# Six of sixteen input blocks of an attention kernel turned by DMA instead of TensorE, and the first projections reordered

## The edit

Blocks 10 to 15 take the path of the second sequence: split in rows on ScalarE and GpSimd into four pairs of buffers, and turned by DMA. GpSimd takes the offset of block 1 ahead of the split of the weights of V. On TensorE the second K comes directly behind its Q, and half of V comes ahead of the third and the fourth Q; VectorE and ScalarE take their reads in the order that follows. The diff, without its hunk headers and with less context:

```diff
+DMAT = 10
+    parts_at = [nc.lookup_mloc(t).addr for t in (xio_t, G[1], xin[4], xin[5])]
...
-    INVERSE = [(4, 1), (5, 1)] + [(b, 2) for b in range(6, 30, 2)] + [(30, 1), (31, 1)]
+    INVERSE = [(4, 1), (5, 1), (6, 2), (8, 2)] + [(b, 1) for b in range(10, 14)] + [(b, 2) for b in range(14, 30, 2)] + [
+        (30, 1), (31, 1)]
     def wait_xT(e, b):
-        if b < NTB:
+        if b < DMAT:
             e.wait_ge(v_xl, b + 1)
+        elif b < NTB:
+            e.wait_ge(t_y[parts(b)], 32 * ((b - DMAT) // 4 + 1))
+    def parts(b):
+        return (b - DMAT) % 4 if b < NTB else 2 + b % 2
+    def part_no(b):
+        return b - DMAT + 1
     def load_beside(e, b):
-        if b < NTB + 4:
-            e.wait_ge(p_tx, b - 3)
-        else:
-            e.wait_ge(g_xl, b - NTB - 3)
+        e.wait_ge(g_xl, part_no(b - 4))
@@ sync_program
         def x_transposes(b):
-            e.wait_ge(g_xl, b - NTB + 1)
-            e.wait_ge(p_f, 2 * (b - NTB) + 2)
+            e.wait_ge(g_xl, part_no(b))
+            if b >= NTB:
+                e.wait_ge(p_f, 2 * (b - NTB) + 2)
...
-        for b in range(NTB, NTB + 4):
-            load_beside(e, b)
+        x_transposes(10)
+        x_transposes(11)
+        for b in range(12, NTB):
+            x_transposes(b)
+            load_beside(e, b + 4)
@@ tensor_program
         xa_transposes(1)
-        x_transposes(10)
-        x_transposes(11)
         k_proj(1)
+        v_and_xa(2, 0, 0)
+        v_and_xa(2, 0, 1)
         q_proj(2)
-        x_transposes(12)
-        x_transposes(13)
-        for i in range(2):
-            for j in range(2):
-                v_and_xa(2, i, j)
-        x_transposes(14)
-        x_transposes(15)
+        v_and_xa(2, 1, 0)
+        v_and_xa(2, 1, 1)
         k_proj(2)
         xa_transposes(2)
         e.wait_ge(v_kmax, 1)
...
-        q_proj(3)
+        v_and_xa(3, 0, 0)
+        v_and_xa(3, 0, 1)
         e.wait_ge(v_sc, 1)
...
-        for i in range(2):
-            for j in range(2):
-                v_and_xa(3, i, j)
+        q_proj(3)
+        v_and_xa(3, 1, 0)
+        v_and_xa(3, 1, 1)
         k_proj(3)
@@ vector_program
         xa_copy(1)
-        x_low(10)
-        x_low(11)
         stats(14)
         stats(15)
         k_low(1)
         kernel_max(0)
...
+        va_low(2, 0)
         kernel_max(1)
         q_low(2)
-        x_low(12)
-        x_low(13)
         kernel_max(2)
-        va_low(2, 0)
+        kernel_max(3)
         va_low(2, 1)
-        x_low(14)
-        x_low(15)
-        kernel_max(3)
...
+        va_low(3, 0)
         e.wait_ge(p_kb, 1)
         e.tensor_copy(invsc[:, :], PS[:, 0:3]).then_inc(v_is, 1)
-        q_low(3)
         e.wait_ge(v_is, 1)
         stacked_b()
-        va_low(3, 0)
+        q_low(3)
         va_low(3, 1)
@@ scalar_program
         normalize(9)
+        x_high(10)
         va_high(1, 1)
         xT_high(8)
         xT_high(9)
-        normalize(10)
-        normalize(11)
+        x_high(11)
         q_high(1)
-        xT_high(10)
-        xT_high(11)
-        normalize(12)
-        normalize(13)
+        x_high(12)
+        x_high(13)
         k_high(1)
         e.dma_start(b_st[:, :], lbst_hbm[:, :]).then_inc(ld_b, 16)
+        va_high(2, 0)
+        x_high(14)
+        x_high(15)
         q_high(2)
-        xT_high(12)
-        xT_high(13)
-        normalize(14)
-        normalize(15)
-        va_high(2, 0)
         va_high(2, 1)
-        xT_high(14)
-        xT_high(15)
         k_high(2)
...
@@ gpsimd_program
+        offset(1)
         e.wait_ge(ld_va, 16)
         e.tensor_copy(va_h[:, :], va_st).then_inc(g_vah, 1)
...
-        offset(1)
...
-        for b in range(6, NTB, 2):
-            inverse(b)
+        inverse(6)
+        inverse(8)
+        inverse(10)
+        inverse(11)
+        x_low(10)
+        inverse(12)
+        x_low(11)
+        inverse(13)
+        x_low(12)
+        x_low(13)
+        inverse(14)
+        x_low(14)
+        x_low(15)
```

## The program it belongs to

```python
# x: (16, 2048, 1024) f32; w_q, w_k, w_v: (1024, 128); w_o: (128, 1024); kernel: (1024, 1024); rank 16
xn = _layernorm(x)
q, k, v = xn @ w_q, xn @ w_k, xn @ w_v
A = softmax(q @ k.T / sqrt(128))
s = ((A @ v) * head_dim_mask) @ w_o
w = clip(round(kernel / scale), -8, 7) * scale      # scale = max(abs(kernel)) / 7
g = silu(xn @ w + bias + (xn @ a) @ b)
y = x + s * g
```

## Where the time went without the edit

| | |
|---|---|
| time before, median | 621.35 us |
| lowest of the runs | 620.43 us |
| profiled execution: its own time | 623.12 us |
| its span on the slowest core (cores: 616.9 to 621.5) | 621.5 us |
| TensorE busy (share of the span) | 596.8 us (96%) |
| VectorE, ScalarE, GpSimd busy | 382.2, 280.9, 176.1 us |
| idle TensorE on the first 175 us, all waits | 10.1 + 7.6 + 1.1 us |
| GpSimd busy from 40 to 60 us and from 60 to 80 us | 4.18 and 7.32 us |

### Profiler output for the unedited kernel

One profiled execution on the slowest core, in us unless ns is written; L12 is line 12 of the kernel. 1 busy time (PEld: TensorE's weight loads), 2 busy tenths in 40 slices (PEclk: granted clock), 3 DMA queues, 4 the chain that ended last, 5 costly groups with the idle time before them and its releaser, 6 DMA issues.

```text
span 621.5 us, 13000 instructions; the slowest of 8 cores (616.9 to 621.5 us)
## 1 busy us (share of the span) xinstructions
PE 596.8 (96%) x4563; PEld 358.1 (58%) x4563; DVE 382.2 (61%) x606; ACT 280.9 (45%) x435; POOL 176.1 (28%) x209
## 2 busy tenths in 40 slices
PE   1799999999999999999999999999999999999996
PEld 1797656465555555565557666455555565555563
DVE  2687956766767677666754411466566665666564
ACT  2566526655355465553554521334443433334440
POOL 1732307133322434243244820001221111111203
PEclk9999999999999999999999999999999999999999
DMA  7894320569989999999897760185657767775566
GB/s 222 277 317 138 102 69 2 114 150 192 215 188 195 236 172 236 193 191 220 184 211 193 157 82 1 27 172 143 136 136 169 156 153 160 153 162 137 136 153 186
DMA packets 184430, 99.99 MB, mean 161 GB/s; under 512 B 170800, under 2 KB 170800, under 8 KB 183856
## 3 DMA queue, kind: packets, MB, share of 16 engines
q1 hardware_dynamic: 182064, 91.58, 65.5%
q10 hardware_dynamic: 2304, 7.60, 4.4%
HBM read 40.44 MB, written 16.78 MB: 92 GB/s over the span
## 4 chain that ended last, share of the span: by engine, by line
PE 95%; DMA 2%; DVE 1%; issue 0%; POOL 0%; ACT 0%; SPq 0%; DVEq 0%; ACTq 0%; POOLq 0%
PE W L461 18%; PE W L460 18%; PE W L482 4%; PE W L484 4%; PE W L483 4%; PE PS L441 4%; PE PS L442 4%; PE PS L440 4%; PE W L408 3%; PE W L409 3%; PE W L410 3%; PE PS L345 2%; PE W L353 2%; PE W L357 2%; PE W L355 2%; PE PS L353 2%
## 5 line engine op out<-in xcount | busy, mean ns | idle before, releaser
L460 PE MATMUL W<-q_sb,xTh 128*128 128x512 bf16 x512 | 194.0, 379 | 0.0
L461 PE MATMUL W<-q_sb,xTl 128*128 128x512 bf16 x512 | 194.0, 379 | 0.0
L1107 POOL TENSOR_TENSOR xio<-G,xio 128x1024 f32<-128x1024 f32 x31 | 73.1, 2357 | 304.4 <-DVE G L661 288.0
L935 ACT ACTIVATE A_sb<-PS,nmax 128x1024 f32<-128x1024 f32 x64 | 70.7, 1111 | 127.0 <-DVE nmax L688 127.0
L700 DVE TENSOR_TENSOR Al<-A_sb,Ah 128x1024 bf16<-128x1024 f32 x64 | 83.9, 1349 | 55.4 <-ACT Ah L911 55.4
L685 DVE TENSOR_REDUCE nm<-PS 128x1 f32<-128x1024 f32 x64 | 78.0, 1223 | 19.0 <-PE PS L442 17.1
L460 PEld LDWEIGHTS W<-q_sb,xTh 128*128 128x128 bf16 x512 | 50.1, 98 | 60.3
L461 PEld LDWEIGHTS W<-q_sb,xTl 128*128 128x128 bf16 x512 | 50.1, 98 | 60.3
L484 PE MATMUL W<-ATl,Vh 128*128 128x128 bf16 x496 | 84.7, 219 | 0.0
L483 PE MATMUL W<-ATh,Vl 128*128 128x128 bf16 x496 | 84.7, 219 | 0.0
L482 PE MATMUL W<-ATh,Vh 128*128 128x128 bf16 x496 | 84.7, 219 | 0.0
(11 more groups left out here) (147 smaller groups left out, 952.7 us busy)
## 6 DMA issues: line engine op xcount, KB each, us to landing
xio<-x SPq DMA_DIRECT2D x32, 512.0 KB, 4.2
y<-xio SPq DMA_DIRECT2D x31, 512.0 KB, 3.1
xin<-x SPq DMA_DIRECT2D x20, 512.0 KB, 5.6
xin<-x ACTq DMA_DIRECT2D x12, 512.0 KB, 4.4
arena<-kern SPq DMA_DIRECT2D x4, 1024.0 KB, 9.5
ATh<-Ah SPq DMA_TRANSPOSE x64, 3.8
ATl<-Al SPq DMA_TRANSPOSE x64, 3.7
xio<-va SPq DMA_DIRECT2D x1, 576.0 KB, 12.2
```

What stands on the lines that cost most here:

```text
L460: e.matmul(ps, xT_chunk(xTh, c, b), mv_, start=c == 0, stop=False)
L461: e.matmul(ps, xT_chunk(xTl, c, b), mv_, start=False, stop=False)
L935: e.activation(A_sb[:, h * 1024:(h + 1) * 1024], PS[:, h * 1024:(h + 1) * 1024], Act.Exp, bias=nmax[:, i:i + 1], scale=1.0, accum_out=asum ...
L1107: e.tensor_tensor(xio[b % 2], G[b % 2][:, :], xio[b % 2], Alu.add).then_inc(g_out, 1)
```

## On the chip

New time over old: 1.0096, so slower.

The changed kernel takes 626.96 us (median) against 621.34 us of the kernel before: ratio 1.0096, 95% interval 1.0070 to 1.0122 (here and below, the ratio leaves out executions in which the cores of one or both dies ran at a visibly lower clock, so that it is not quite the quotient of the medians). It is slower by about 6 us, where 1.5 us less had been forecast.

A forecast was written before the change was run, and what follows sets the result against it. The prediction took TensorE to bound the kernel, with its 5.25 us of saved work turning into idle time. It summed 621.35 - 0.7 (offset) - 0.8 (earlier attention) to about 619.8 us, between 616 and 624.

The forecast's parts named there:

- a gain of 0.7: At the start: block 1's offset no longer queues behind the weight split; about 0.7 us kept of that.
- a gain of 0.8 us: Between the projections and attention: attention begins only some 0.5 to 1 us earlier, entered in the sum as 0.8 us.
- TensorE's saved 5.25 us: Six fp32 block transposes leave TensorE, at most 5.25 us; this work turns into idle time.
- the serial chain: GpSimd and ScalarE steps for blocks 12 to 15, each waiting its turn; third Q evicted at about 80 us.
- one wait, at xa: Transposes of xa for group 2 start near 86 us, as before; TensorE, ahead by up to 5 us, waits there.
- the strongest way to the other side: Late DMA transposes of block 11 and gaps lowering TensorE's clock lose some 3 us, 624.5 us; no chance of its own.
- the DMA transposes might come late for the third Q: Block 11's DMA transposes land late for the third Q; with the clock's fall, some 3 us lost; no separate chance.
- attention keeps its pace: Attention itself, after the projections, runs at the same pace as before; no term in the sum.
- its own strongest rival: At the third Q and in new gaps: late transposes of block 11 plus a falling clock, 624.5 us; no separate chance.

## Looking back

### Why the prediction was wrong

The main cause of the measured loss of about 6 us is the move of one small operation: block 1's offset (0.26 us on GpSimd), taken ahead of the split of V's weights, costs about 3 us by itself where a gain of 0.7 had been forecast. The rest is that the six transposes taken from TensorE gave nothing back: the stage in which they stood became 1.3 us longer on the median core, where a gain of 0.8 us had been forecast, and the cores spread more. The first Q below is that of blocks 0 to 3, the fourth that of blocks 12 to 15; xa of the third group (blocks 8 to 11) stands between the third and the fourth.

- **That 0.7 us would be gained from taking the offset of block 1 ahead of the split of V's weights: wrong, and the largest error.** This move costs about 3 us: made by itself in the kernel before it gives 623.97 us against 620.98 (ratio 1.0044), and undone in the changed kernel it gives 623.73 us instead of 626.96. On core 7 GpSimd, which had begun V's split at 10.5 us, now stands still for ScalarE's deviation of block 1 until 11.6; block 2's offset, behind both splits, comes 1.0 us later; TensorE turns block 1 2.2 us earlier and then waits for block 2, and its granted clock is 0.50 between 24 and 28 us where it had been 1.00. Over the eight cores TensorE reaches full speed for good at a median of 27 us instead of 21, and the matmuls ahead of the first Q take 12.2 us instead of 9.7, while the idle time among and before them doesn't grow (14.6 us against 15.2). The step was read from the one profiled core, where V's weights came 2.1 us behind ScalarE's deviation (14.3 against 12.2 us), so that the offset would have held nothing up; on five of the other seven they came 0.3 to 1.5 us ahead of it. The sum also had no term for a TensorE that starts earlier and then has a gap.

- **That TensorE's saved 5.25 us (three pairs of f32 block transposes at 1.75 us) would turn into idle time: right.** In the changed kernel the third Q waits 2.5 to 3.8 us for the DMA on every core, and xa of the third group starts at 86.1 us on the median core, later than the 82.8 of the kernel before, though six transposes are gone ahead of it. On the profiled core the serial chain came within a microsecond of what was forecast (third Q read at 80.2, low half of V at 85.9, xa at 86.6 us); part of that is luck, as the profiled core before was itself about 3.5 us later than the median core and the changed kernel's late start made its second Q begin at the same 54 us. The forecast had one wait, at xa. Three stand in a row, for block 11, for xa and for block 15, and shortening one moved it to the next: with the offset put back, the loads behind the transposes and block 11's low half drawn ahead on GpSimd, the wait stood at xa with 4.8 us; with two kernel maxima drawn ahead on VectorE as well, it stood at the fourth Q with 3.6 to 4.7. The cause is that the six blocks' inverses, row copies (`x_high`), low halves (`x_low`) and transposes pass one after another through GpSimd, ScalarE and SP's queue, so that even then the fourth Q couldn't start sooner than 35.4 us behind the second (median core).

- **That attention would begin 0.8 us earlier because the waits cost no more than the work saved: wrong.** The clock had been named only as the strongest way to the other side, with 3 us. On the profiled core the granted clock was 0.51 behind a wait of 2.4 us for xa, and half of V's fourth group took 4.4 us instead of 3.1. The waits and the clock together take back 6.6 us on the median core where 5.25 were saved, 1.3 us net. The Trainium skill, "TensorE: Matmul & The Clock Gate", Part 1, states that the array is at 1.2 GHz when it has idled and at 2.4 GHz when it is kept busy; the trace agrees in part. Matmuls of 512 columns took 501 ns on average behind a wait of 3.8 us (in a run with the offset put back and the maxima drawn ahead) against 379 otherwise, but the profiled core's third Q, behind a wait of 2.8 us, ran at 1.00.

- **That the DMA transposes might come late for the third Q: right, and they also came late for the fourth.** The third Q waits longer (median 2.8 us, against 0.6 at the fourth), but later work hides part of that wait, because xa starts about 32.5 us behind the second Q either way. The waits of up to about 2 us at the fourth Q have only attention behind them. In SP's queue the loads of blocks 16 to 18 stand between the transposes; on the slowest core block 15's low half landed 6.46 us after its issue and the fourth Q began at 93.7 us. With the four loads behind all transposes and the offset put back the kernel took 621.88 us, 2 us less than with the offset put back alone, though the profiles don't show by which wait. That leaves 0.13% over the kernel before.

- **That attention keeps its pace: right,** 494.0 us before and after.

The range, up to 624 us, would just have held the kernel without the moved offset (623.73 us), but not for the reason of the forecast, which lay below the kernel before. Its upper end also lay below the 624.5 us that the prediction gave for its own strongest rival.

What stays open: the first loss is time at a low clock, as the idle time ahead of the first Q doesn't grow, but no run held the clock up by itself, nor kept V's split early with block 1 early too. The new order of the projections and the inverses taken for one block at a time were never run apart from the transposes, so that their shares aren't known.

### What to carry to other kernels

Work taken from the busiest engine only counts where what replaces it comes in time: follow the replacement's own chain (here statistics, inverse, normalisation, row copy, low half, transposes in one queue) to the point at which the busy engine needs it, and look for the next wait behind each one that you remove. A wait on a TensorE that was never idle can be paid twice, in idle time and in the clock after it; here it was on some cores and not on others, for waits of the same length. Before moving a small operation ahead of a long one in an engine's order, look at several cores: the profiled slowest core can be the very one on which the order is reversed by a late transfer.

### What the runs showed of the hardware that was not expected

- A wait of 2.4 us ahead of xa was followed by a granted clock of 0.51 in the next 3.5 us; behind a wait of 0.6 us at the same place, in the run with block 11's low half and the maxima drawn ahead, it read 1.00 between 80 and 82 us. The length of the wait alone doesn't tell: with the offset put back, the third Q waited 2.39 us on two cores and then took 6.9 us on one and 5.2 on the other.
- A DMA transpose of a 128x1024 bf16 block (256 KB) took 5.6 us to land on the slowest core, with loads of 512 KB that took 5.2 us (medians) in between, and 3.4 to 3.7 us in a run with the offset put back and the loads of blocks 16 to 19 behind all transposes. In that run core 7's DMA engines, busy throughout, moved 199 GB/s while the transposes of blocks 14 and 15 were in flight (77 to 79 us) and 415 GB/s while those four loads were (84 to 88 us). The Trainium skill, "Advanced Engine Details and Errata", X-Bar Transpose (TRN2), states that transposes are as fast as plain DMAs; the trace doesn't agree for this shape, with about half the rate.
- The issue of one transpose held SP for 1.2 to 3.3 us against 0.52 for a load of 512 KB, so that block 15's transposes, ready at 82.6 us on GpSimd, began to be issued at 85.35.
